# Relative attention: the shifted position scores and the row maxima, one head at a time

## The chip, the cores and the metric

The kernel runs on the eight cores of one Trainium2 chip. The batch of 32 sequences is split, four to a core; nothing passes between cores. The metric is the device time of the slowest core in microseconds (us). Three runs of the kernel before took 274.01, 275.28 and 275.68 us; the median is 275.28 us.

## The reference, cut to what matters

Four blocks follow each other on x of 128 tokens by 256 channels: cross attention with 16 heads, a "ragged" attention with 8 heads, a decayed sum, and at last relative attention with 16 heads and a mixture of 32 experts. The change touches the softmax of the relative attention alone:

```
ac  = einsum('bihd,bjhd->bhij', q, k)              # content scores, 128 x 128 a head
bd  = einsum('bihd,phd->bhip', q, p)[.., i, i-j+S-1] # position scores, shifted row by row
att = softmax((ac + bd) * scale)                   # needs the maximum of each row
out = einsum('bhij,bjhd->bihd', att, v) @ wo
```

After it come a layernorm, a router that keeps 4 of the 32 experts, and for each expert two products, relu(x2 @ keys) and h @ values, the second added with the gate of the token.

## The kernel before, in words

A core works on 12 steps: cross, ragged and relative attention for each of its four sequences. A step has units of four heads (four units in cross and relative, two in ragged), so there are 16 relative units on a core. A score tile of four heads is 128 partitions by 512 fp32 columns and fills one PSUM bank.

A relative unit goes like this. TensorE multiplies queries with the table of positions (L790), ScalarE copies the products to SBUF (L992), SyncE stores them to memory and loads them back shifted by a row each (L589, L599), into `rel_shifted`, called `bd` in the code. TensorE makes the content scores in a bank (`scores`, L793, matmul on L813). VectorE adds the two in `add_shifted` (L1186, the add on L1190), in place in `bd`, and then takes the row maxima of the four heads, negated, in `maxima` (L1192, L1197). ScalarE computes the exponentials and their sums head by head (`exps`, L994, L1001). TensorE transposes the probabilities (L824), VectorE or ScalarE copies them out (L1208, L1008), TensorE multiplies with the values (L836).

The experts are taken two at a time, for two sequences at a time. TensorE makes the hidden layer (L898, 12 matmuls), ScalarE its high part (L1053), VectorE its low part (L1266), TensorE the outputs (L919, 12 matmuls for two experts), VectorE adds them with the gate (L1279, four instructions). The experts of the first two sequences begin while the last relative units are still open.

The order on every engine is fixed at build time: `timetable` simulates the stages with costs and urgencies and writes a list for each engine, in which `shift` (L1186) and `max` (L1192) are two stages of VectorE. Engines then meet through semaphores. `scores` waits until the last user of its bank has been read: relative units alternate between banks 0 and 1 in the first two sequences and all use bank 0 in the last two. `neg_max` has two buffers, so the maxima of a unit wait for the exponentials of the unit two before (`probs_ready`).

Of the kernel before, what the change touches and what calls it, by code (L numbers as in the profile page):

```python
# [19 lines left out]
ACT = mybir.ActivationFunctionType  # L20
ALU = mybir.AluOpType
AX = mybir.AxisListType.X
# [34 lines left out]
def step(layer, b):  # L57

    return SEQUENCE.index((layer, b)) if (layer, b) in SEQUENCE else -1


def kind(n):
    return SEQUENCE[n][0]


def batch(n):
    return SEQUENCE[n][1]
# [7 lines left out]
def units(n):  # L75

    return 2 if kind(n) == RAGGED else 4


def unit_index(n, u):  # L80

    return sum(units(i) for i in range(n)) + u
# [4 lines left out]
DIRECT = [kind(n) != RELATIVE for n in range(STEPS) for u in range(units(n))]  # L87
FIRST_STACK = unit_index(step(RELATIVE, 0), 0)
# [10 lines left out]
def score_banks(k):  # L99

    if DIRECT[k]:
        return ((0, 1), (6, 7))[k % 2]
    return (k % 2,) if k < unit_index(LATE, 0) else (0,)
# [27 lines left out]
def last_scores(k):  # L131

    return max((j for j in range(k) if not set(score_banks(j)).isdisjoint(score_banks(k))), default=-1)
# [4 lines left out]
    return max((j for j in range(k) if bank(j, *i) == bank(k, *i)), default=-1)  # L138


HASTE = [-6000, 0, 2000, 1000, -6000, 0, 6000, -6000, 3000, 1000, 2000, 4000]

EXPERTS = ("hidden", "hid_high", "hid_low", "outputs", "added")
# [32 lines left out]
def timetable():  # L176
# [158 lines left out]

    urgency = {key: way[key] + (0 if key[0] in EXPERTS + WEIGHTS else HASTE[key[1]]) + STAGE_HASTE.get(key[0], 0) for key in stages}
    moved = 16500
# [37 lines left out]
def members(n, u):  # L375

    if kind(n) == RELATIVE:
        t, p = u // 2, u % 2
        return [(r, t, p, 8 * t + 2 * r + p) for r in range(GROUPS)]
    if kind(n) == CROSS:  # L380
        t, pair = u // 2, u % 2
        return [(2 * pair + side, t, p, 8 * t + 4 * pair + 2 * side + p) for p in range(2) for side in range(2)]
    return [(2 * side + p, u, p, 4 * u + 2 * side + p) for p in range(2) for side in range(2)]
# [12 lines left out]
def wait(eng, sem, value):  # L396

    if value > 0:
        eng.wait_ge(sem, value)
# [19 lines left out]
def build(nc, a, out):  # L419
    with ExitStack() as ctx:  # L420
        def sb(name, shape, dt=F32):
            return ctx.enter_context(nc.sbuf_tensor(name, shape, dt))

        def sem(name):
            return ctx.enter_context(nc.semaphore(name))

        def sems(name, n):
            return [sem(f"{name}{i}") for i in range(n)]
# [26 lines left out]
        sums, rec = sb("sums", [P, B, 16]), sb("rec", [P, B, 16])  # L455
# [8 lines left out]
        pr, prT = sb("probs", [P, 2, 4, S]), sb("probsT", [P, 2, 4, S])  # L464
        nmax = sb("neg_max", [P, 2, 4])
        rel_new, bd = sb("rel_rows", [P, 2, 4, RELP]), sb("rel_shifted", [P, 4, 4, S])
# [23 lines left out]
        banks = [psum[:, i] for i in range(8)]  # L490
# [9 lines left out]
        def copied(eng, k):  # L500

            wait(eng, pT_copied_act, sum(ON_ACT[:max(0, k + 1)]))
            wait(eng, pT_copied_dve, max(0, k + 1) - sum(ON_ACT[:max(0, k + 1)]))

        def score_view(k):

            width = 4 // len(score_banks(k))
            return psum[:, score_banks(k)[0]:score_banks(k)[-1] + 1, 0:width * S].rearrange("p a (h s) -> p a h s", h=width)

        def score_part(k, i):  # L510

            return psum[:, score_banks(k)[i % len(score_banks(k))], i // len(score_banks(k)) * S:(i // len(score_banks(k)) + 1) * S]
# [18 lines left out]
        v_done, v_copied = sem("v_done"), sem("v_copied")  # L531
        squared, decayed_done, decayed_copied = sem("squared"), sem("decayed_done"), sem("decayed_copied")
        rel_done, rel_copied = sem("rel_done"), sem("rel_copied")
        rel_summed = sem("rel_summed")
        rel_stored, rel_loaded = sems("rel_stored", 4), sems("rel_loaded", 4)
        scores_done, max_ready, probs_ready = sem("scores_done"), sem("max_ready"), sem("probs_ready")
        pT_done, pT_copied_act, pT_copied_dve, heads_done = sem("pT_done"), sem("pT_copied_act"), sem("pT_copied_dve"), sem("heads_done")
# [13 lines left out]
        with nc.Block() as block:  # L551
# [147 lines left out]
            def _(pe):  # L699
# [74 lines left out]
                def half(p):  # L774

                    return slice(p * (P // 2), (p + 1) * (P // 2))
# [16 lines left out]
                def scores(n, u):  # L793
                    k, b = unit_index(n, u), batch(n)

                    user = last_scores(k)
                    if user >= 0 and not DIRECT[user]:
                        pe.wait_ge(rel_summed, user - FIRST_STACK + 1)
                    elif user >= 0:
                        pe.wait_ge(probs_ready, user + 1)  # L800
                    if kind(n) != RELATIVE:
                        pe.wait_ge(placed, n + 1)
                        height = 32 if kind(n) == CROSS else 64
                        for i, (r, t, p, h) in enumerate(members(n, u)):
                            rows = slice(32 * r // height * height, (32 * r // height + 1) * height)
                            ins = nc.tensor.matmul(score_part(k, i), q_own[rows, n % 2, p, t, :], k_all[rows, n % 2, t, :], start=True, stop=True)  # L806
                        ins.then_inc(scores_done, 1)
                        return
                    if k and DIRECT[k - 1]:
                        copied(pe, k - 1)  # L810
                    pe.wait_ge(stack_filled, PICKS * (b + 1))
                    for i, (r, t, p, h) in enumerate(members(n, u)):
                        ins = nc.tensor.matmul(score_part(k, i), stack[half(p), b % STACKS, 0, r, t, :], stack[half(p), b % STACKS, 1, r, t, :], start=True, stop=True)  # L813
                    ins.then_inc(scores_done, 1)
# [88 lines left out]
                def outputs(q, j):  # L903
# [13 lines left out]
                    for t in range(GB):  # L917
                        for i, (hp, vp) in enumerate(passes):
# [3 lines left out]

                stage = dict(input_T=lambda n, u: input_T(n), qk=lambda n, u: queries_keys(n), v=lambda n, u: project_values(n), decayed=lambda b, u: decayed_sums(b),
                             positions=lambda n, u: positions(), pick=pick_terms, rel=rel_products, scores=scores, transpose=transposes, values=values,
                             inverse_T=lambda n, u: inverse_T(n), out=lambda n, u: output(n), expert_T=lambda n, u: expert_input_T(n), logits=lambda n, u: logits(n),
                             hidden=lambda q, u: hidden(q), outputs=outputs)
# [4 lines left out]
            def _(act):  # L931
# [62 lines left out]
                def exps(n, u):  # L994
                    k, b = unit_index(n, u), batch(n)
                    act.wait_ge(max_ready, k + 1)

                    wait(act, pT_done, k - 1)
                    for i, (r, t, p, h) in enumerate(members(n, u)):
                        own_scores = score_part(k, i) if DIRECT[k] else bd[:, u, i, :]  # L1000
                        ins = nc.scalar.activation(pr[:, k % 2, i, :], own_scores, ACT.Exp, bias=nmax[:, k % 2, i:i + 1], accum_out=sums[:, b, h:h + 1])  # L1001
                    ins.then_inc(probs_ready, 1)

                def copy_pT(n, u):
# [58 lines left out]
            def _(dve):  # L1063
# [114 lines left out]
                def low_parts(n):  # L1178
# [4 lines left out]
                        ins = nc.vector.tensor_tensor(lo, ps, hi, ALU.subtract)  # L1183
                    ins.then_inc(qk_split, 1)

                def add_shifted(n, u):  # L1186
                    k, b = unit_index(n, u), batch(n)
                    dve.wait_ge(scores_done, k + 1)
                    dve.wait_ge(rel_loaded[u], 16 * (b + 1))
                    nc.vector.tensor_tensor(bd[:, u], banks[score_banks(k)[0]].rearrange("p (h s) -> p h s", h=4), bd[:, u], ALU.add).then_inc(rel_summed, 1)  # L1190

                def maxima(n, u):  # L1192
                    k = unit_index(n, u)
                    wait(dve, probs_ready, k - 1)
                    if not DIRECT[k]:
                        dve.wait_ge(rel_summed, k - FIRST_STACK + 1)
                        nc.vector.tensor_reduce(nmax[:, k % 2], bd[:, u], AX, ALU.max, negate=True).then_inc(max_ready, 1)  # L1197
                        return
                    dve.wait_ge(scores_done, k + 1)

                    at = nmax[:, k % 2].rearrange("p (h a) -> p a h", a=len(score_banks(k)))
                    nc.vector.tensor_reduce(at, score_view(k), AX, ALU.max, negate=True).then_inc(max_ready, 1)  # L1202
# [144 lines left out]
```

## Time and profile before

| | us |
|---|---|
| median of 3 runs | 275.28 |
| profiled execution, its own time | 275.6 |
| its span on the slowest core (core 4) | 273.8 |
| spans of the eight cores | 266.5 to 273.8 |
| TensorE busy | 238.3 (87%) |
| VectorE busy | 212.2 (78%) |
| ScalarE busy | 153.1 (56%) |
| GpSimd busy | 109.9 (40%) |

The span runs from the first to the last instruction; the profiled execution took 1.8 us more than its span. Busy time is an average over stages. The relative units lie between 117 and 205 us on core 4, the experts between 166 and the end. What counts is which engine, transfer or wait ends last in a stretch.

### The profile page before, as it was taken

What the parts mean: (1) busy time and instruction counts of PE and PEld (TensorE: products, weight loads), DVE (VectorE), ACT (ScalarE), POOL (GpSimd) and SP (SyncE); (2) the same over time, 40 slices, a digit from 0 to 9 for tenths busy, and PEclk for the clock granted to TensorE, in tenths of its full rate; (3) what the DMA queues carried; (4) which work ended last, traced back from release to release, by engine and by line L of the source; (5) the groups of instructions that cost most, each with busy time, mean ns of one, the idle gap of its engine ahead of it and who ended that gap; (6) DMA issues with size and microseconds to landing.
All of it is one profiled execution on the core that took longest, in us unless ns stands there. A gap on an engine that the chain in (4) does not pass through costs nothing.

```text
span 273.8 us, 6188 instructions; the slowest of 8 cores (266.5 to 273.8 us)
## 1 busy us (share of the span) xinstructions
PE 238.3 (87%) x2008; PEld 184.5 (67%) x2008; DVE 212.2 (78%) x562; ACT 153.1 (56%) x535; POOL 109.9 (40%) x156
## 2 busy tenths in 40 slices
PE   0578999997979867979869879999999999999993
PEld 0556876775767656645545746778787789888882
DVE  1267558788898986878876556897998999988886
ACT  2055569797648737779988587572641151221210
POOL 4037699999988996797620010000000200000000
PEclk9999999999989989999995699999999999999999
DMA  7999656530513222576664055544000001000001
GB/s 121 298 241 280 206 116 178 145 79 23 134 43 114 73 82 78 160 218 206 156 219 152 12 192 147 168 151 143 12 2 4 0 2 41 0 0 4 2 0 38
DMA packets 29214, 29.01 MB, mean 106 GB/s; under 512 B 2176, under 2 KB 25984, under 8 KB 29056
## 3 DMA queue, kind: packets, MB, share of 16 engines
q1 hardware_dynamic: 28752, 28.55, 36.4%
q8 instruction: 17, 0.28, 0.4%
q14 instruction: 13, 0.11, 0.2%
q10 hardware_dynamic: 432, 0.08, 0.1%
HBM read 19.18 MB, written 9.44 MB: 105 GB/s over the span
## 4 chain that ended last, share of the span: by engine, by line
PE 46%; DVE 17%; issue 10%; ACT 10%; POOL 8%; DMA 6%; DVEq 0%; SPq 0%; ACTq 0%
PE bank L898 12%; PE bank L919 11%; PE bank L724 7%; ACT probs L1001 5%; PE bank L806 3%; DVE t L1279 3%; PE bank L824 3%; DMA ctxT<-in_ctxT 3%; DMA rel_shifted<-rel_scratch 2%; POOL keys_lo L668 2%; PE bank L836 2%; DVE q_own L1266 2%; DVE probsT L1208 1%; POOL vals_staged L661 1%; DMA rel_scratch<-rel_rows 1%
## 5 line engine op out<-in xcount | busy, mean ns | idle before, releaser
L1279 DVE SCALAR_TENSOR_TENSOR t<-bank,gate,t 128x256 f32<-128x256 f32 x124 | 52.5, 476 | 4.8 <-PE bank L919 4.6
L1053 ACT ACTIVATE q_own<-bank 128x512 f16<-128x512 f32 x32 | 19.0, 595 | 54.7 <-PE bank L919 33.4
L919 PE MATMUL bank<-vals_hi,q_own 128*128 128x256 f16 x256 | 47.7, 273 | 0.4 <-DVE q_own L1266 0.3
L638 POOL TENSOR_TENSOR var<-mean_var,eps 128x1 f32<-128x1 f32 x28 | 6.7, 238 | 97.4 <-DVE mean_var L1098 97.2
L1001 ACT ACTIVATE probs<-bank,neg_max 128x128 f32<-128x128 f32 x96 | 33.7, 364 | 19.5 <-DVE neg_max L1202 18.5
L919 PE MATMUL bank<-vals_lo,q_own 128*128 128x256 f16 x128 | 34.9, 273 | 0.0
L824 PE MATMUL bank<-shape_constants,probs 128*128 128x128 f32 x160 | 26.4, 290 | 4.3 <-DVE probsT L1208 2.3
L1001 ACT ACTIVATE probs<-rel_shifted,neg_max 128x128 f32<-128x128 f32 x64 | 24.8, 393 | 6.4 <-DVE neg_max L1197 6.4
L919 PEld LDWEIGHTS bank<-vals_hi,q_own 128*128 128x128 f16 x256 | 25.1, 98 | 4.0 <-DVE q_own L1266 0.6
L898 PE MATMUL bank<-x2T_hi,keys_hi 128*128 128x256 f16 x128 | 24.4, 272 | 1.3 <-DVE q_own L1266 1.3
L824 PEld LDWEIGHTS bank<-shape_constants,probs 128*128 128x128 f32 x160 | 19.0, 148 | 9.6 <-issue 4.3
L1208 DVE COPY probsT<-bank 128x512 f32<-128x512 f32 x28 | 19.1, 683 | 7.4 <-PE bank L824 6.5
L898 PE MATMUL bank<-x2T_hi,keys_lo 128*128 128x256 f16 x128 | 24.4, 273 | 0.0
L898 PE MATMUL bank<-x2T_lo,keys_hi 128*128 128x256 f16 x128 | 24.4, 272 | 0.0
L1266 DVE SCALAR_TENSOR_TENSOR q_own<-bank,q_own 128x512 f16<-128x512 f32 x32 | 21.9, 683 | 2.4 <-ACT q_own L1053 2.2
L1202 DVE TENSOR_REDUCE neg_max<-bank 128x4 f32<-128x512 f32 x24 | 16.4, 687 | 9.2 <-PE bank L806 8.9
L806 PE MATMUL bank<-k_all,q_own 32*128 32x128 f32 (+1 forms) x192 | 17.0, 326 | 3.7 <-DVE k_all L1176 3.7
L836 PE MATMUL bank<-probsT,v 128*32 128x128 f32 x320 | 20.0, 285 | 0.3 <-DVE probsT L1208 0.2
L1001 ACT ACTIVATION_READ_ACCUMULATOR probs<-bank,neg_max 128x1 f32 x96 | 19.5, 203 | 0.0
L806 PEld LDWEIGHTS bank<-k_all,q_own 32*128 32x128 f32 (+1 forms) x192 | 12.6, 209 | 8.8 <-issue 6.2
L640 POOL TENSOR_TENSOR rstd<-var,minushalf 128x1 f32<-128x1 f32 x28 | 15.9, 568 | 2.2
L668 POOL TENSOR_TENSOR keys_lo<-keys_staged,keys_hi 128x512 f16<-128x512 f32 x12 | 14.4, 1203 | 2.1 <-ACT keys_hi L1033 2.1
(142 smaller groups left out, 532.1 us busy)
## 6 DMA issues: line engine op xcount, KB each, us to landing
rel_scratch<-rel_rows SPq DMA_DIRECT2D x8, 512.0 KB, 4.0
rel_shifted<-rel_scratch SPq DMA_DIRECT2D x16, 256.0 KB, 3.9
rel_scratch<-cross_weights SPq DMA_DIRECT2D x8, 512.0 KB, 4.0
keys_staged<-in_keys SPq DMA_DIRECT2D x24, 128.0 KB, 3.0
vals_staged<-in_values SPq DMA_DIRECT2D x12, 256.0 KB, 4.2
cross_weights<-in_cross_weights SPq DMA_DIRECT2D x2, 512.0 KB, 8.4
ragged_weights<-in_ragged_weights SPq DMA_DIRECT2D x1, 1024.0 KB, 15.4
relative_weights<-in_relative_weights SPq DMA_DIRECT2D x2, 512.0 KB, 6.4
```

What stands on the lines that cost most here:

```text
L668: nc.gpsimd.tensor_tensor(lo, scaled_w, hi, ALU.subtract).then_inc(lo_split, 1)
L724: ins = nc.tensor.matmul(ps[:, t, :], w[:, k, t * P:(t + 1) * P], src[:, k, :], start=(k == 0), stop=(k == KT - 1))
L806: ins = nc.tensor.matmul(score_part(k, i), q_own[rows, n % 2, p, t, :], k_all[rows, n % 2, t, :], start=True, stop=True)
L824: ins = nc.tensor.transpose(banks[pT_bank(k)][:, i * S:(i + 1) * S], pr[:, k % 2, i, :], m["ident"])
L836: ins = nc.tensor.matmul(psY[32 * r:32 * r + 32, t, :], v[:, b, side, t * P + 32 * r:t * P + 32 * r + 32], prT[:, k % 2, i, :], start=(sid ...
L898: ins = nc.tensor.matmul(banks[hidden_bank(q)][:, j * width:(j + 1) * width], keys[kp][:, k, CHUNK * c + j, :], x2p[xp][:, k, group * widt ...
L919: ins = nc.tensor.matmul(banks[bank][:, t * D:(t + 1) * D], hT[q % 2][hp][:, j * width + t * P:j * width + (t + 1) * P], vals[vp][:, e, :] ...
L1001: ins = nc.scalar.activation(pr[:, k % 2, i, :], own_scores, ACT.Exp, bias=nmax[:, k % 2, i:i + 1], accum_out=sums[:, b, h:h + 1])
L1053: nc.scalar.activation(hT[q % 2][0][:], banks[hidden_bank(q)], ACT.Relu).then_inc(h_hi, 1)
L1208: nc.vector.tensor_copy(prT[:, k % 2], banks[pT_bank(k)].rearrange("p (h s) -> p h s", h=4)).then_inc(pT_copied_dve, 1)
L1266: nc.vector.scalar_tensor_tensor(hT[q % 2][1][:], banks[hidden_bank(q)], 0.0, hT[q % 2][0][:], ALU.max, ALU.subtract).then_inc(h_ready, 1)
L1279: nc.vector.scalar_tensor_tensor(acc[:, b], part, own, acc[:, b], ALU.mult, ALU.add).then_inc(y_added, 1)
```

## The change

The add over four heads (one instruction of 128x512) and the maximum over four heads (another) are replaced by four instructions of 128x128, one a head. Each of the four computes `-(score + shifted)`, writes it over `bd`, and gives the least value of each row, which is the negated maximum. Two of the four stand in the stage `shift`, two in the stage `max`. The exponentials of relative units read the negated scores and so use a scale of -1. The semaphore `rel_summed` is gone: the next user of the score bank on TensorE now waits for the maxima. The wait for the exponentials of the unit two before moves from `max` to the front of `shift`.

```diff
@@ scores (TensorE) @@
                     if user >= 0 and not DIRECT[user]:
-                        pe.wait_ge(rel_summed, user - FIRST_STACK + 1)
+                        pe.wait_ge(max_ready, user + 1)
@@ exps (ScalarE) @@
-  ... nc.scalar.activation(pr[:, k % 2, i, :], own_scores, ACT.Exp, bias=nmax[:, k % 2, i:i + 1], accum_out=sums[:, b, h:h + 1])
+  ... nc.scalar.activation(pr[:, k % 2, i, :], own_scores, ACT.Exp, scale=1.0 if DIRECT[k] else -1.0, bias=nmax[:, k % 2, i:i + 1], accum_out=sums[:, b, h:h + 1])
@@ VectorE @@
+                def sum_and_least(n, u, i):
+                    k = unit_index(n, u)
+                    return nc.vector.tensor_tensor_reduce(bd[:, u, i], score_part(k, i), bd[:, u, i], -1.0, FAR, ALU.add, ALU.min, nmax[:, k % 2, i:i + 1])
 
                 def add_shifted(n, u):
                     k, b = unit_index(n, u), batch(n)
+                    wait(dve, probs_ready, k - 1)
                     dve.wait_ge(scores_done, k + 1)
                     dve.wait_ge(rel_loaded[u], 16 * (b + 1))
-                    nc.vector.tensor_tensor(bd[:, u], banks[...], bd[:, u], ALU.add).then_inc(rel_summed, 1)
+                    sum_and_least(n, u, 0)
+                    sum_and_least(n, u, 1)
 
                 def maxima(n, u):
                     k = unit_index(n, u)
+                    if not DIRECT[k]:
+                        sum_and_least(n, u, 2)
+                        sum_and_least(n, u, 3).then_inc(max_ready, 1)
+                        return
                     wait(dve, probs_ready, k - 1)
-                    if not DIRECT[k]:
-                        dve.wait_ge(rel_summed, k - FIRST_STACK + 1)
-                        nc.vector.tensor_reduce(nmax[:, k % 2], bd[:, u], AX, ALU.max, negate=True).then_inc(max_ready, 1)
-                        return
```

The costs of the stages in `timetable`, and so the order on every engine, stay as they are.

## Rows read from the trace of the kernel before

**Rows 1.** Windows, 20 us of the expert stage: engines' busy us, clock, DMA share, GB/s.
```profile
240.00:260.00 20.00, 20.00 (x186) 17.91 (x185) 17.12 (x39) 4.78 (x8) 0.00 (x0) 1.00 0.01 2
```

**Rows 2.** Page, costliest groups: busy, mean ns of one | idle before, releaser.
```profile
L1001 ACT ACTIVATE probs<-rel_shifted,neg_max 128x128 f32<-128x128 f32 x64 | 24.8, 393 | 6.4 <-DVE neg_max L1197 6.4
```

**Rows 3.** Waits of TensorE and ScalarE from 141 to 145 us: total, times, longest.
```profile
PE bank L824 <- ACT probs L1001: 1.2, 1, 1.2
...
ACT probs L1001 <- DVE neg_max L1197: 1.2, 1, 1.2
```

**Rows 4.** Waits of TensorE and ScalarE from 170 to 182 us.
```profile
PE bank L790 <- ACT cross_weights L992: 0.3, 1, 0.3
PE bank L790 <- ACT rel_rows L992: 0.3, 1, 0.3
PE bank L824 <- ACT probs L1001: 0.2, 1, 0.2
...
ACT probs L1001 <- DVE neg_max L1197: 3.6, 2, 2.3
```

**Rows 5.** Windows: the three rounds of experts with a relative unit in each.
```profile
189.59:193.08 3.49, 3.13 (x31) 2.52 (x30) 3.39 (x8) 1.31 (x5) 0.00 (x0) 1.00 0.29 75
193.08:196.63 3.55, 3.32 (x30) 2.75 (x31) 3.45 (x8) 2.24 (x11) 0.00 (x0) 1.00 0.00 0
196.63:200.18 3.55, 3.35 (x40) 2.65 (x41) 3.45 (x8) 2.09 (x9) 0.00 (x0) 1.00 0.02 5
```

**Rows 6.** Timeline of VectorE, round of 190.87: start us, us, instruction.
```profile
190.87 0.68 DVE L1190 TENSOR_TENSOR rel_shifted<-bank,rel_shifted 128x512 f32<-128x512 f32 x1
191.65 0.69 DVE L1197 TENSOR_REDUCE neg_max<-rel_shifted 128x4 f32<-128x512 f32 x1
192.25 0.68 DVE L1266 SCALAR_TENSOR_TENSOR q_own<-bank,q_own 128x512 f16<-128x512 f32 x1
```

**Rows 7.** Timeline of VectorE, the unit at 140.39.
```profile
140.39 0.69 DVE L1190 TENSOR_TENSOR rel_shifted<-bank,rel_shifted 128x512 f32<-128x512 f32 x1 [1.28 <-DMA rel_shifted<-rel_scratch]
141.19 0.69 DVE L1197 TENSOR_REDUCE neg_max<-rel_shifted 128x4 f32<-128x512 f32 x1
141.79 0.40 DVE L1106 TENSOR_SCALAR xn<-aux_all,mean_var,rstd 128x256 f32<-128x256 f32 x1
```

**Rows 8.** Timeline of VectorE, two passes of 128x128 and the next instruction.
```profile
50.46 0.47 DVE L1162 TENSOR_TENSOR v<-bank,rows 128x128 f32<-128x128 f32 x2
50.86 0.68 DVE L1202 TENSOR_REDUCE neg_max<-bank 128x4 f32<-128x512 f32 x1
```

**Rows 9.** Timeline of VectorE, the nearest instruction pair with an internal state.
```profile
169.08 0.09 DVE L1260 MATCH_VALUE_LOAD rest<-top,sel 128x8 f32 x1
...
169.16 0.18 DVE L1260 MATCH_REPLACE8 rest<-top,sel 128x32 f32<-128x32 f32 x1
```

**Rows 10.** Groups of VectorE by form, a pass of one column.
```profile
L1090 DVE TENSOR_SCALAR moe_gate<-tanh_gates 128x1 f32<-128x1 f32 x1 | 0.1, 148 | 0.0
```

**Rows 11.** Timeline of ScalarE, exponentials with their sums.
```profile
142.22 0.19 ACT L1001 ACTIVATION_READ_ACCUMULATOR probs<-rel_shifted,neg_max 128x1 f32 x1
142.31 0.39 ACT L1001 ACTIVATE probs<-rel_shifted,neg_max 128x128 f32<-128x128 f32 x1
```

**Rows 12.** Timeline of TensorE, content scores and what follows them.
```profile
130.14 0.40 PE L813 MATMUL bank<-qk_stack 64*128 64x128 f16 x4
130.87 2.02 PE L724 MATMUL bank<-xnT,relative_weights 128*128 128x128 f32 x16 [0.33 <-ACT xnT L952]
```

**Rows 13.** Timeline of ScalarE and VectorE, end of a unit's exponentials, add two units on.
```profile
193.83 0.19 ACT L1001 ACTIVATION_READ_ACCUMULATOR probs<-rel_shifted,neg_max 128x1 f32 x1
...
197.97 0.68 DVE L1190 TENSOR_TENSOR rel_shifted<-bank,rel_shifted 128x512 f32<-128x512 f32 x1
```

**Rows 14.** Windows and timeline of TensorE: the stretch at the lower clock.
```profile
148.00:155.00 7.00, 6.72 (x32) 5.83 (x32) 4.23 (x16) 4.58 (x22) 0.00 (x0) 0.50 0.16 41
...
151.13 3.75 PE L724 MATMUL bank<-xnT,relative_weights 128*128 128x128 f32 x16 [0.28 <-ACT xnT L952]
```

More of the change, by code:

```diff
@@ L138, in last_in_bank @@
     return max((j for j in range(k) if bank(j, *i) == bank(k, *i)), default=-1)
+FAR = 3.0e38
 HASTE = [-6000, 0, 2000, 1000, -6000, 0, 6000, -6000, 3000, 1000, 2000, 4000]
@@ L533, in build @@
         rel_done, rel_copied = sem("rel_done"), sem("rel_copied")
-        rel_summed = sem("rel_summed")
         rel_stored, rel_loaded = sems("rel_stored", 4), sems("rel_loaded", 4)
@@ L1000, in exps @@
                         own_scores = score_part(k, i) if DIRECT[k] else bd[:, u, i, :]
-                        ins = nc.scalar.activation(pr[:, k % 2, i, :], own_scores, ACT.Exp, bias=nmax[:, k % 2, i:i + 1], accum_out=sums[:, b, h:h + 1])
+                        ins = nc.scalar.activation(pr[:, k % 2, i, :], own_scores, ACT.Exp, scale=1.0 if DIRECT[k] else -1.0, bias=nmax[:, k % 2, i:i + 1], accum_out=sums[:, b, h:h + 1])
                     ins.then_inc(probs_ready, 1)
@@ L1184, in low_parts @@
                     ins.then_inc(qk_split, 1)
+                def sum_and_least(n, u, i):
+                    k = unit_index(n, u)
+                    return nc.vector.tensor_tensor_reduce(bd[:, u, i], score_part(k, i), bd[:, u, i], -1.0, FAR, ALU.add, ALU.min, nmax[:, k % 2, i:i + 1])
                 def add_shifted(n, u):
                     k, b = unit_index(n, u), batch(n)
+                    wait(dve, probs_ready, k - 1)
                     dve.wait_ge(scores_done, k + 1)
                     dve.wait_ge(rel_loaded[u], 16 * (b + 1))
-                    nc.vector.tensor_tensor(bd[:, u], banks[score_banks(k)[0]].rearrange("p (h s) -> p h s", h=4), bd[:, u], ALU.add).then_inc(rel_summed, 1)
+                    sum_and_least(n, u, 0)
+                    sum_and_least(n, u, 1)
                 def maxima(n, u):
                     k = unit_index(n, u)
+                    if not DIRECT[k]:
+                        sum_and_least(n, u, 2)
+                        sum_and_least(n, u, 3).then_inc(max_ready, 1)
+                        return
                     wait(dve, probs_ready, k - 1)
-                    if not DIRECT[k]:
-                        dve.wait_ge(rel_summed, k - FIRST_STACK + 1)
-                        nc.vector.tensor_reduce(nmax[:, k % 2], bd[:, u], AX, ALU.max, negate=True).then_inc(max_ready, 1)
-                        return
                     dve.wait_ge(scores_done, k + 1)
```

## The prediction

> **What bounds the kernel now.** I read the windows first. From about 206 us to the end TensorE never rests: 20.00 us busy of 20.00, at the full clock, and VectorE follows with 17.12 [rows 1]. Nothing that VectorE does before 206 us can shorten that stage; it can only make it begin earlier. So the question is how much earlier TensorE leaves the stretch from 117 to 206 us, where the 16 relative units are.
>
> Next come the waits. A unit's add and maximum are on the path when somebody waits for them. ScalarE waited for the maxima before the exponentials of six of the 16 units, 6.4 us in all [rows 2]. For the other ten, the exponentials were held by ScalarE's own queue, by a transfer or by the scores. Where such a wait reaches TensorE it can be worth something, and it does so in three places. At 141 to 145 us TensorE waited 1.2 us for exponentials that had waited 1.2 us for a maximum [rows 3]. At 170 to 182 us it waited 0.3, 0.3 and 0.2 us for ScalarE, which had waited 3.6 us for two maxima [rows 4]. From 189.59 to 200.18 us there are three rounds of experts with a relative unit in each. VectorE is busy for 3.39 to 3.45 of 3.5 us and TensorE for 3.13 to 3.35 [rows 5], so here VectorE is the bound by its own occupancy. Row by row the add starts at 190.87, the maximum at 191.65 and the low part of the experts' hidden layer, on which TensorE waits, at 192.25, one right behind the other [rows 6]. TensorE's idle time in these rounds, 0.36 + 0.23 + 0.20 = 0.79 us [rows 5], is all that a faster unit can give back there.
>
> **What is removed.** A unit's two passes are each about 0.69 us long, and what counts is when the next instruction starts. The maximum starts 141.19 - 140.39 = 0.80 us after the add, since it waits for the add's result, and the next instruction starts 141.79 - 141.19 = 0.60 us after the maximum [rows 7]; in the round at 190.87 these are 0.78 and 0.60 [rows 6]. So a unit holds VectorE for 1.38 us, and its maxima are ready 1.49 us after it starts (141.19 + 0.69 - 140.39).
>
> **What is added.** Four passes of 128x128 from a PSUM bank and SBUF. The nearest row is the addition of the value bias, the same operands' places and size: two of them, then the next instruction 50.86 - 50.46 = 0.40 us after the first, so 0.20 us each [rows 8]. The fused pass has no row here: it also keeps a running minimum and must hand it over. If that costs nothing, a head takes 0.20 us and a unit 0.80; this is the lower end. If the hand-over is an instruction of its own, three rows bound it. VectorE's load of match values, also an instruction that moves only an internal state, is followed 0.08 us later (169.16 - 169.08) [rows 9]. A pass of one column lasts 148 ns [rows 10]. ScalarE has this very thing, a read of the accumulator after each exponential: 0.19 us long, of which the next exponential waits for 0.09 (142.31 - 142.22) [rows 11]. I take 0.08 to 0.09, as the first is on the same engine and the second is the same operation: 0.285 us a head, 1.14 us a unit. For the upper end no pass overlaps its read: 0.27 us (0.47 - 0.20) [rows 8] plus the 0.19 us of ScalarE's read, 0.46 a head, 1.84 a unit.
>
> By my value a unit gives VectorE back 1.38 - 1.14 = 0.24 us, and its maxima are ready after 3 x 0.285 + 0.27 + 0.08 = 1.2 us, 0.3 sooner. The wait of the maximum for its own engine's add is gone, which is most of the gain: (0.80 - 0.60) of it.
>
> The Trainium skill, "VectorE: DVE Perf Modes", section "The DRAIN you can't avoid", holds that the next Vector instruction doesn't start until the pipeline is empty, and its rules for kernel authors advise to minimise the number of instructions rather than fuse. This trace does not bear out the first for independent passes: 0.20 us from start to start of passes that last 0.27 [rows 8]. Taken literally, with its (N+151)/0.96 ns, the four passes and four reads of one column would be 4 x (291 + 158) ns = 1.80 us against 2 x 691 ns = 1.38, an estimate from that page alone; by it the change loses 0.42 us a unit.
>
> **What is moved.** TensorE's next scores in the same bank now wait for the end of the unit, not for its add: 0.5 us later (1.2 against 0.68). In the first two sequences the next user is two units on, and the scores at 130.14 are the clearest case, since they stood waiting for an add. They would start about 0.5 us later, at 130.65, take 0.4 and so hold the projections at 130.87 for some 0.2 us [rows 12]. But what happens at 131 doesn't set the time of the next unit that counts: a reload of shifted rows releases the add at 140.39 [rows 7]. In the rounds the next scores stand behind some 3.1 us of TensorE's own work [rows 5], more than the 1.2 us of a unit. I cost the moved bank at 0; its cover is TensorE's own work, and without it the cost is 0.5 us at a place. The wait for exponentials moved ahead of the add costs nothing: the tightest one ends at 194.02, for an add that starts at 197.97 [rows 13]. Behind that wait in VectorE's queue stands the whole of its list, but four microseconds of slack cover it. A scale of -1 in the exponential changes no size. No DMA is added. SyncE's reload for the next sequence follows the exponentials, so it can only move with them; the transfer that held the add at 140.39 for 1.28 us [rows 7] is behind ScalarE's copies and stays.
>
> **The sum**, against the profiled execution's 275.6 us (273.8 of span, 1.8 around it). At 141 us: the maxima 0.3 us sooner, of 1.2 that TensorE waited: 0.3. At 170 to 182: two units in a row at 0.24, of 0.8 that TensorE waited: 0.5. Three rounds at 0.24: 0.7, just under the 0.79 cap. The other ten units: 0. Total 1.5 us, 275.6 becomes 274.1. The profiled execution stands 0.3 above the median of 275.28, so the forecast is **273.8 us**.
>
> **The rivals.** (1) *The read doesn't overlap and a fused head costs more than the two old passes.* The place is the same six units, and the point that decides is 1.38 / 4 = 0.345 us a head, which is 0.145 us on top of the plain pass; a one-column pass lasts 0.148 [rows 10], right at it. With 0.27 + 0.15 = 0.42 a head a unit takes 1.68 us and loses 0.30; six units lose 1.8, and 275.28 becomes 277.1. At the upper end, 0.46 a head, six times 0.46 are 2.8: 278.1. For it: eight small instructions in place of two. Against it: the overlap of small passes and of ScalarE's reads [rows 8, 11]. The skill's rule above comes out here (six times 0.42 give 277.8, an estimate). Chance 0.2. (2) *The units get faster and nothing comes of it.* ScalarE's and TensorE's queues take over at 141 and at 170 to 182, and only part of the rounds is given back: a gain of 0 to 0.7, so 275 us. For it: at 170 to 182 TensorE waited for single copies of position rows, which have other inputs too [rows 4]. Chance 0.2. (3) *The hand-over is free, or the clock moves.* At 0.80 a unit the maxima come 0.6 us sooner at 141, the 0.8 of rows 4 and the 0.79 of rows 5 are all given back: 2.2 us, 273.1. Besides, TensorE ran at 1.2 GHz (granted 0.50) for the 7 us from 148 to 155, soon after it had stood idle for those 1.2 us; sixteen projections took 3.75 us there against 2.02 at 2.4 GHz [rows 12, 14]. A shorter gap before it may shift that stretch; if it vanished, some 2 us more would go, 271.5. It may as well fall on denser work. Chance 0.18. My forecast has 0.42.
>
> **How the numbers follow.** The likeliest case gives 273.8, with 273 to 274.6 as its own range. The range of 8 in 10 takes in rival 2 and most of rival 1 above, the free hand-over and part of the clock's return below: 271.9 to 277.5. One per cent is 2.75 us, about what a measurement of this kernel can tell from no change. Under 272.5 lie the better half of rival 3 and a little of the forecast with luck in the clock: 0.18. Over 278.0 lies the upper end of rival 1, with a lower clock in one more stretch: 0.12. The rest, 0.70, is within 1%.
>
> **What would show it.** Right: fused passes of about 0.28 us that start 0.28 to 0.29 us apart, the instruction after a unit 1.14 us after its start; rounds near 3.3 us in place of 3.55, with TensorE no longer idle for VectorE's low part; scores after 130 us later by half a microsecond with nothing behind them. Wrong: starts over 0.345 us apart, rounds longer than 3.55, TensorE waiting for the maxima before scores, a stretch at the lower clock elsewhere, or a span that differs though the stretch from 117 to 206 us doesn't.

## The result

Over 16 runs each, side by side, the median went from 274.95 to 272.36 us. The ratio is 0.9943, with a 95% interval of 0.9919 to 0.9967: 1.6 us less, 0.9 to 2.2. The medians lie 2.6 us apart because they include the few executions of either kernel that run several per cent longer with a lower granted clock on one die, which the ratios and all averages of spans below leave out. The forecast was 1.5 us less. It was right in sign and size, but three of its terms were not, and their errors cancelled by luck.

The page of the changed kernel, lines of its head and of its costliest groups (busy us, mean ns of one | idle before, releaser):

```profile
span 272.2 us, 6268 instructions; the slowest of 8 cores (267.4 to 272.2 us)
...
PE 237.6 (87%) x2008; PEld 183.9 (68%) x2008; DVE 206.2 (76%) x658; ACT 153.2 (56%) x535; POOL 109.7 (40%) x156
...
L1001 ACT ACTIVATE probs<-rel_shifted,neg_max 128x128 f32<-128x128 f32 x64 | 24.8, 396 | 3.7 <-DVE neg_max L1189 3.5
...
L1189 DVE CUSTOM_DVE_ANT_0 rel_shifted<-bank,rel_shifted 128x128 f32<-128x128 f32 x64 | 14.7, 284 | 3.2 <-DMA rel_shifted<-rel_scratch 3.2
```

VectorE has 96 instructions more (562 before) and 6 us less of busy time (212.2 before). ScalarE's idle time for the maxima fell from 6.4 [rows 2] to 3.5 us. The new passes stand on L1189. The groups of VectorE by form have their second half, which the page leaves out:

```profile
L1189 DVE DVE_READ_ACCUMULATOR2_ANT neg_max<- 128x1 f32 x64 | 5.2, 82 | 0.0
```

So the hand-over of the minimum is an instruction of its own, 82 ns long. What it costs is told by the starts. VectorE's timeline, start us, us, in a round of experts with a relative unit in it, and the instruction after the unit (the reads are left out here):

```profile
190.40 0.28 DVE L1189 CUSTOM_DVE_ANT_0 rel_shifted<-bank,rel_shifted 128x128 f32<-128x128 f32 x1
190.61 0.28 DVE L1189 CUSTOM_DVE_ANT_0 rel_shifted<-bank,rel_shifted 128x128 f32<-128x128 f32 x1
190.82 0.28 DVE L1189 CUSTOM_DVE_ANT_0 rel_shifted<-bank,rel_shifted 128x128 f32<-128x128 f32 x1
191.03 0.28 DVE L1189 CUSTOM_DVE_ANT_0 rel_shifted<-bank,rel_shifted 128x128 f32<-128x128 f32 x1
191.28 0.69 DVE L1273 SCALAR_TENSOR_TENSOR q_own<-bank,q_own 128x512 f16<-128x512 f32 x1
```

Passes start 0.21 us apart, as near as the plain additions of the same size (0.20) [rows 8]. The same is seen with the reads shown, at the first unit:

```profile
121.73 0.29 DVE L1189 CUSTOM_DVE_ANT_0 rel_shifted<-bank,rel_shifted 128x128 f32<-128x128 f32 x1 [0.87 <-DMA rel_shifted<-rel_scratch]
121.95 0.08 DVE L1189 DVE_READ_ACCUMULATOR2_ANT neg_max<- 128x1 f32 x1
121.95 0.29 DVE L1189 CUSTOM_DVE_ANT_0 rel_shifted<-bank,rel_shifted 128x128 f32<-128x128 f32 x1
```

The read and the next pass start together at 121.95: the read is hidden whole. A unit holds VectorE for 0.84 to 0.88 us (191.28 - 190.40) in place of 1.38, twice the saving that was forecast.

Where that went is clearest from the starts of the units. From each core's timeline of VectorE, in us, the medians over the eight cores of one profiled execution; from unit 9 on the cores agree within 0.02 (the last column within 0.4), before it they scatter by 0.8 to 3.3 us:

```
kernel                unit 1-5  5-9    9-11   11-12  12-13  13-14  14-15  15-16  16-end
before                16.07  17.01  14.16   4.95   5.39   9.59   3.55   3.55   75.70
changed               15.88  16.80  14.16   4.64   5.15   9.56   3.05   3.05   75.75
changed, once more    16.06  16.92  14.16   4.64   5.15   9.56   3.05   3.05   75.72
```

From unit 11 to the end this is 0.31 + 0.24 + 0.03 + 0.50 + 0.50 - 0.05 = 1.53 us, as much as the ratio gives. The granted clock was 1.00 on every core from unit 11 to 230 us in both kernels, so none of it is the clock's. Before the change TensorE stood idle once in each round of experts, each time for VectorE's low part of the hidden layer (L1266), never for the exponentials:

```profile
193.08 0.38 PE L898 MATMUL bank<-x2T_hi,keys_hi 128*128 128x256 f16 x2 [0.36 <-DVE q_own L1266]
196.63 0.38 PE L898 MATMUL bank<-x2T_hi,keys_hi 128*128 128x256 f16 x2 [0.23 <-DVE q_own L1266]
200.18 0.38 PE L898 MATMUL bank<-x2T_hi,keys_hi 128*128 128x256 f16 x2 [0.20 <-DVE q_own L1266]
```

Windows of two rounds in the changed kernel (the columns are those of rows 5) show why a round stops at 3.05:

```profile
187.00:190.05 3.05, 3.05 (x31) 2.48 (x29) 2.25 (x7) 0.60 (x1) 0.00 (x0) 1.00 0.33 89
190.05:193.11 3.06, 3.06 (x31) 2.49 (x29) 3.06 (x15) 2.25 (x9) 0.00 (x0) 1.00 0.00 0
```

TensorE is busy throughout, and in the second so is VectorE; the run on half the columns below tells which of them is the bound. Before, TensorE was busy for 3.13 and 3.32 us of the first two such rounds [rows 5], yet the same work fits into 3.05. The chain of waits (start us, us, what) now runs through TensorE alone there:

```profile
189.20 1.42 PE bank L898 x12
190.62 1.31 PE bank L919 x12
191.93 0.33 PE bank L813 x4
192.25 1.42 PE bank L898 x12
193.67 1.31 PE bank L919 x12
```

### The profile page after: what moved, and what is told of

It reads as the page before. It is cut to its first block, busy times and chain, and to the rows that moved or that the text cites. A ratio compares the mean times of both kernels' runs of the same rounds, so it can differ in the third digit from the quotient of the medians.

```text
span 272.2 us, 6268 instructions; the slowest of 8 cores (267.4 to 272.2 us)
## 1 busy us (share of the span) xinstructions
PE 237.6 (87%) x2008; PEld 183.9 (68%) x2008; DVE 206.2 (76%) x658; ACT 153.2 (56%) x535; POOL 109.7 (40%) x156
## 4 chain that ended last, share of the span: by engine, by line
PE 52%; DVE 13%; ACT 12%; issue 8%; POOL 7%; DMA 6%; SPq 0%; DVEq 0%; ACTq 0%
PE bank L898 14%; PE bank L919 13%; PE bank L724 6%; ACT probs L1001 6%; PE bank L824 4%; PE bank L806 3%; DMA ctxT<-in_ctxT 3%; PE bank L751 2%; DVE t L1286 2%; PE bank L836 2%; DMA rel_shifted<-rel_scratch 2%; DMA rel_scratch<-rel_rows 2%; PE bank L790 2%; PE bank L763 1%; PE bank L851 1%
## 5 line engine op out<-in xcount | busy, mean ns | idle before, releaser
L1189 DVE CUSTOM_DVE_ANT_0 rel_shifted<-bank,rel_shifted 128x128 f32<-128x128 f32 x64 | 14.7, 284 | 3.2 <-DMA rel_shifted<-rel_scratch 3.2
```

## The experiments

The theory: VectorE's time in a unit is what pays, where VectorE ends last, down to a floor that TensorE sets. The rivals: the gain came from elsewhere (the stretch before 170 us, the clock); or from the waits (of the maximum for the add, of ScalarE for the maxima) and not from the passes. Ratios are against the kernel before, with their 95% intervals.

**Where: the three rounds alone, and the other thirteen units alone.**

```diff
+FUSED = lambda k: k >= FIRST_STACK + 13      # the other kernel: k < FIRST_STACK + 13
 def add_shifted(n, u):
...
+    if not FUSED(k):
+        (the add over four heads, and in maxima the maximum over four heads)
...
```

> Fused passes only in the last three relative units (14 to 16, the three rounds of experts); the thirteen before keep the add of 512 and the maximum of 512. Theory: a round is as long as its longer engine, VectorE (1.38 + 0.60 + 1.57 = 3.55 us before, 3.01 with fused passes) or TensorE (3.05). The starts of units 14 to 15 and 15 to 16 come 3.05 us apart as with the whole change (3.55 before), the starts of 11 to 12 and 12 to 13 stay at 4.95 and 5.40 us. The time falls by 1.0 us, ratio 0.996. Rival (the gain comes from the stretch before 170 us or from the waits of ScalarE, and the rounds are given back later in TensorE's queue): ratio 1.000, though the rounds are shorter.

> The counterpart: fused passes in relative units 1 to 13, the old two passes in 14 to 16. Theory: 4.64 us from unit 11 to 12 and 5.15 from 12 to 13 (4.95 and 5.40 before), 3.55 in the rounds as before; the time falls by 0.5 to 0.6 us, ratio 0.998. The ten units before unit 11 are worth nothing: the median over cores from unit 1 to 11 stays within 0.4 us of 47.1. Rival: the first thirteen carry most of the gain of 1.6 us, ratio 0.995.

Measured: 272.90 us, ratio 0.9983 (0.9960 to 1.0006), and 273.42 us, 1.0005 (0.9978 to 1.0033). Unit starts:

```
kernel                unit 11-12  12-13  13-14  14-15  15-16  16-end
rounds alone             4.88   5.39   9.56   3.05   3.06   75.70
first thirteen alone     4.65   5.14   9.56   3.48   3.48   75.64
```

The rounds give their 0.50 us each with nothing fused before them, and the end follows: 16-end is unchanged. The first thirteen give theirs at 11 to 13 alone. From unit 11 to the end the two are 1.1 and 0.8 us shorter than before; the ratios, with intervals of 0.6 to 0.8 us to either side, agree with the first and hardly with the second. They go by the slowest core. Averaged over all eight cores, which scatters less, the spans were 0.67 and 0.54 us shorter, each to within 0.4: the thirteen units do gain, and the two add up to what the whole change gives by the same average, 1.02 us to within 0.4. All three averages lie 0.2 to 0.5 us below the gain from unit 11 on, so the stretch before unit 11 doesn't carry the gain; it may even have lost a few tenths, which its own scatter hides, and the cause of that is not shown. One surprise: the old passes here take 3.48 and 4.88 us, not 3.55 and 4.95. The moved wait below explains it.

**How much: two more passes in a unit, and half a pass.**

```diff
                     if not DIRECT[k]:
+                        for j in range(2):
+                            nc.vector.tensor_tensor(spare[:, j], score_part(k, j), m["ident"], ALU.add)
                         sum_and_least(n, u, 2)
...
```

The lines left out are the tile `spare` and a semaphore that keeps its writes in order.

```diff
-  tensor_tensor_reduce(bd[:, u, i], score_part(k, i), bd[:, u, i], ...
+  tensor_tensor_reduce(bd[:, u, i, 0:S // 2], score_part(k, i)[:, 0:S // 2], bd[:, u, i, 0:S // 2], ...
```

> The whole change, and in each relative unit two more passes of 128x128 (score plus a constant, written to a spare tile that nobody reads) between heads 2 and 3. Theory: VectorE's time is what counts. A unit holds it for 0.84 + 2 x 0.20 = 1.24 us, a round is 3.42 us, 0.37 over 3.05 and 0.13 under the 3.55 of before; unit 11 to 12 takes 4.64 + 0.25 to 0.40. Against before the time is 0.3 to 0.6 us shorter, ratio 0.998. Rival (what pays is the wait of the maximum for its own engine's add, gone whatever the passes cost): rounds stay at 3.05 to 3.15, ratio 0.994 as with the whole change.

> The whole change with each fused pass on 64 of its 128 columns, so that half of each score tile is neither added nor in the maxima. A pass takes 0.14 us in place of 0.21, a unit 0.56. Theory: the rounds are TensorE's now and stay at 3.05 us; unit 11 to 12 and 12 to 13 may fall by another 0.1 to 0.28 each; the time falls by at most 0.3 to 0.5 us below the changed kernel, ratio 0.993 against before. Rival (VectorE still bounds the rounds): 2.77 us a round, ratio 0.991 or less.

Measured: 273.29 us, ratio 0.9981 (0.9953 to 1.0009), and 272.32 us, 0.9960 (0.9937 to 0.9983).

```
kernel                unit 11-12  12-13  13-14  14-15  15-16  16-end
two more passes          4.80   5.39   9.56   3.41   3.41   75.57
half the columns         4.64   5.11   9.56   3.05   3.05   75.74
```

Two passes added put 0.36 us on a round, where the rival had expected 0 to 0.10: nearly the passes' own time, as VectorE's timeline of that kernel shows, the spare ones of 0.20 us between the fused ones of 0.21 (reads left out):

```profile
188.14 0.28 DVE L1191 CUSTOM_DVE_ANT_0 rel_shifted<-bank,rel_shifted 128x128 f32<-128x128 f32 x1
188.35 0.29 DVE L1191 CUSTOM_DVE_ANT_0 rel_shifted<-bank,rel_shifted 128x128 f32<-128x128 f32 x1
188.56 0.48 DVE L1206 TENSOR_TENSOR spare<-bank,shape_constants 128x128 f32<-128x128 f32 x2
188.96 0.28 DVE L1191 CUSTOM_DVE_ANT_0 rel_shifted<-bank,rel_shifted 128x128 f32<-128x128 f32 x1
```

With half the columns a unit takes 0.56 us, and nothing gets shorter but 12-13, by 0.04. VectorE now stands idle instead, waiting for ScalarE's high part, which waits for TensorE. Its timeline on core 0 (reads left out):

```profile
185.47 0.21 DVE L1189 CUSTOM_DVE_ANT_0 rel_shifted<-bank,rel_shifted 128x64 f32<-128x64 f32 x1
185.60 0.22 DVE L1189 CUSTOM_DVE_ANT_0 rel_shifted<-bank,rel_shifted 128x64 f32<-128x64 f32 x1
185.75 0.22 DVE L1189 CUSTOM_DVE_ANT_0 rel_shifted<-bank,rel_shifted 128x64 f32<-128x64 f32 x1
185.89 0.22 DVE L1189 CUSTOM_DVE_ANT_0 rel_shifted<-bank,rel_shifted 128x64 f32<-128x64 f32 x1
186.34 0.69 DVE L1273 SCALAR_TENSOR_TENSOR q_own<-bank,q_own 128x512 f16<-128x512 f32 x1 [0.22 <-ACT q_own L1053]
```

So 3.05 us is TensorE's floor. The 4.64 from unit 11 to 12 doesn't move with shorter passes either, and there the change has TensorE busy for 4.56 us (the window begins at the unit's first pass on the slowest core):

```profile
170.07:174.71 4.64, 4.56 (x38) 3.32 (x38) 4.45 (x18) 2.80 (x11) 0.00 (x0) 1.00 0.33 118
```

The expected gain over the change of up to 0.5 us was not there.

**ScalarE's wait for the maxima, head by head.**

```diff
                     for i, (r, t, p, h) in enumerate(members(n, u)):
+                        if not DIRECT[k]:
+                            act.wait_ge(head_ready, 4 * (k - FIRST_STACK) + i + 1)
...
```

Each of the four passes signals `head_ready`, and TensorE's next scores wait for the fourth signal.

> The whole change, and ScalarE waits head by head: each fused pass signals, and the exponential of a head starts when its own pass is done, not when all four are. VectorE's time is as after the change. Theory: where ScalarE waits for the maxima (three times, 3.5 us in all, after the change) it starts up to 0.63 us sooner, so unit 11 to 12 or 12 to 13 gains up to 0.3 us more where TensorE waits for the exponentials, the rounds stay at 3.05; ratio 0.992 to 0.994 against before. Rival (the maxima are no longer what ends last for the exponentials, or the signals of four passes cost time of their own): the same as after the change, 0.994, or 0.996.

> The change with ScalarE waiting head by head, once more. Theory: ScalarE's wait for the maxima is halved, and its next work waits for TensorE's products all the same; within 0.1 us of the change from unit 11 on, ratio the same as the change's to within 0.002. Rival (a better version): 0.002 or more below the change.

Measured: 0.9933 (0.9901 to 0.9965), and 0.9945 (0.9914 to 0.9976) in the repeat, where the change itself, measured beside it, had 0.9942 (0.9920 to 0.9965).

> The change itself, unaltered, as the yardstick of the three other kernels. 3.05 us a round, 4.64 us from unit 11 to 12; ratio 0.994.

ScalarE's waits from 112 to 206 us, with head by head and after the change (total, times, longest; the slowest core of each):

```profile
ACT probs L1005 <- DVE neg_max L1193: 1.7, 2, 1.2
```

```profile
ACT probs L1001 <- DVE neg_max L1189: 3.5, 3, 1.8
```

Half of the wait is gone and unit 12-13 is 5.11 in place of 5.15; the rest is the same. ScalarE's next work then waits for TensorE's products. These runs don't tell it from the change. In the rounds the rival that the wait of ScalarE carried the gain falls, as TensorE waited for no exponentials there before the change. Between units 11 and 13 it can have a part: before, TensorE waited 0.25 us for exponentials at 174.15, and after the change it has no such wait there. This run can't part the two, since it starts from fused passes.

**The plan.** The planner's costs for `shift` and `max` set to 420 ns each, so that all queues are reordered.

```diff
-  add("dve", "shift", n, u, 600, ...        add("dve", "max", n, u, 600, ...
+  add("dve", "shift", n, u, 420, ...        add("dve", "max", n, u, 420 if rel else 600, ...
```

> The whole change, and the build-time planner is told what the two stages now cost: 420 ns each in place of 600. The order on every engine changes. Theory: the chain has no free room that a better plan would find, as the rounds are TensorE's: ratio 0.993 to 0.996. Rival: the old order was fitted by urgencies to the old costs and a new one is worse by up to 1 per cent, ratio 1.00 to 1.005; or it is better, 0.990.

Measured: 279.86 us, ratio 1.0222 (1.0169 to 1.0276), worse than both. The new order makes 22.0 us pass between units 11 and 12 and then puts units 12 to 16 within 1.5 to 3.0 us of each other, so that they no longer lie one in a round of experts. The order had been fitted to 600 ns, by urgencies that stay; truer costs alone don't improve it.

**The waits: halves, and one wait moved.** Both start from the kernel before, without fusion.

```diff
-  nc.vector.tensor_tensor(bd[:, u], ...).then_inc(rel_summed, 1)                # 128x512
+  for j in (0, 2): nc.vector.tensor_tensor(bd[:, u, j:j + 2], ...).then_inc(rel_summed, 1)
-  nc.vector.tensor_reduce(nmax[:, k % 2], bd[:, u], ...)
+  for j in (0, 2):
+      dve.wait_ge(rel_summed, 2 * (k - FIRST_STACK) + 1 + j // 2)
+      ins = nc.vector.tensor_reduce(nmax[:, k % 2, j:j + 2], bd[:, u, j:j + 2], ...)
...
```

```diff
 def add_shifted(n, u):
+    wait(dve, probs_ready, k - 1)
...
 def maxima(n, u):
-    wait(dve, probs_ready, k - 1)             # of relative units alone
     dve.wait_ge(rel_summed, k - FIRST_STACK + 1)
```

> The kernel before with its two passes cut in halves of two heads and interleaved: add of heads 0 and 1, add of 2 and 3, maximum of 0 and 1, maximum of 2 and 3 (128x256 each), so that no maximum waits long for its own engine. No fusion. Theory: a pass of 256 columns takes about 0.33 us, a unit 4 x 0.33 = 1.32 to 1.34 in place of 1.38, a round 3.50 in place of 3.55: the time as before, ratio 0.999 to 1.000. Rival (the wait between the two passes was most of what the change gained, as the prediction had it): rounds of 3.35, ratio 0.998.

> The kernel before with one edit: the wait for the exponentials of the unit two before stands ahead of the add, as in the change, not between add and maximum. It was always met long before. Theory (a wait that is already met costs its own handling only where it stands behind a wait that is open, here the maximum's wait for the add): add to maximum falls from 0.79 to 0.72 us, a round from 3.55 to 3.48, unit 11 to 12 from 4.95 to 4.88; in all 0.2 us, ratio 0.999. Rival (a met wait costs nothing, and the 3.48 seen with old passes in other kernels came from something else): 0.79, 3.55 and 4.95, ratio 1.000.

Measured: 0.9998 (0.9964 to 1.0033), and 1.0006 (0.9978 to 1.0035).

```
kernel                unit 11-12  12-13  13-14  14-15  15-16  16-end
halves                   4.88   5.39   9.56   3.48   3.48   75.58
wait moved               4.88   5.41   9.56   3.48   3.48   75.64
```

In the halves no maximum waits for long (add 189.71, maximum 190.37, the next instruction 191.02: 1.31 us a unit), and a round gains 0.07 us. The stall between add and maximum, which the prediction took for most of the gain, is 0.78 - 0.60 = 0.18 us of the 0.50 by the starts [rows 6]. Avoiding it without fusion gives back only 0.07, as four passes of 256 columns take 1.31 us where two of 512 without a stall would take 1.20. The moved wait shows a smaller thing, in VectorE's timeline:

```profile
188.80 0.68 DVE L1191 TENSOR_TENSOR rel_shifted<-bank,rel_shifted 128x512 f32<-128x512 f32 x1
189.51 0.69 DVE L1199 TENSOR_REDUCE neg_max<-rel_shifted 128x4 f32<-128x512 f32 x1
190.12 0.68 DVE L1268 SCALAR_TENSOR_TENSOR q_own<-bank,q_own 128x512 f16<-128x512 f32 x1
```

Add to maximum is 0.71 us, where it was 0.78 to 0.80 [rows 6, 7]: a wait that had long been met cost 0.07 us in front of the maximum, next to the open one, and nothing ahead of the add, which starts 1.57 us after the four gated adds in both kernels (190.87 - 189.30 before, 188.80 - 187.23 here). The change moves that wait too, so 0.07 of its 0.50 us a round is this. It is also why old passes took 3.48 us in the kernels with a part of the units fused, which have that wait ahead of the add as well. At the end of the program 0.07 us in some places is below what the runs resolve.

**The bank handed over later.** The kernel before with one edit, twice.

```diff
                     if user >= 0 and not DIRECT[user]:
-                        pe.wait_ge(rel_summed, user - FIRST_STACK + 1)
+                        pe.wait_ge(max_ready, user + 1)
```

> The kernel before with one edit: TensorE's next scores in a bank wait for the maxima, not for the add, so the bank is handed over 0.8 us later. Theory: TensorE's own work covers it in the rounds (3.55 as before) and from unit 11 on; in the first two sequences TensorE idles before scores by 1 to 2 us in all, with little of it on the path: ratio 0.999 to 1.002. Rival: the handover is on the path in the first two sequences and cost the change part of its gain: unit 1 to 11 is 0.5 us longer, ratio 1.003.

> The kernel before with the score bank handed over after the maxima, once more. Theory A (the late handover is a real cost of about half the gain of the faster passes, in the first two sequences): ratio 1.003 to 1.005 again. Theory B (the 1.0047 was scatter, and TensorE's idle time before the scores is absorbed by what it waits for next): ratio 0.999 to 1.002, and the median over cores from unit 1 to 11 within 0.3 us of 47.1.

Measured: 1.0047 (1.0012 to 1.0082), and 1.0039 (1.0020 to 1.0058) in the repeat: 1.1 to 1.3 us slower for a handover 0.8 us later, by theory A of the repeat. Averaged over the eight cores the spans were 1.03 and 0.84 us longer, each to within 0.4. From unit 11 on every interval is that of the kernel before (4.94 or 4.95, 5.39, 9.58, 3.55, 3.55, 75.70). What changed is TensorE before its scores in the first two sequences. Its timeline on core 3 of the first of the two:

```profile
124.84 0.39 PE L813 MATMUL bank<-qk_stack 64*128 64x128 f16 x4 [0.75 <-DVE neg_max L1197]
131.32 0.39 PE L813 MATMUL bank<-qk_stack 64*128 64x128 f16 x4 [0.75 <-DVE neg_max L1197]
```

TensorE idled there for 1.0 to 2.9 us on every core of the two kernels; in the kernel before it did on two cores of eight. So the loss lies before unit 11. The single executions don't show in which stretch: unit 1 to 11 took 46.84 and 47.33 us against 47.16, and the cores scatter by more. That stays open.

## Why the prediction was right, and where not

**A unit before holds VectorE for 1.38 us**: right; two more passes, halves and moved wait each move the rounds by what the starts say.

**The price of a fused head, 0.285 us**: mis-sized, and with it the term of 0.24 us saved a unit. It was 0.21, the lower end of the bounds. The step that failed is the choice of 0.08 to 0.09 us for the hand-over, taken from the load of match values and from ScalarE's read [rows 9, 11]. VectorE's read is as long as they suggested (82 ns) but starts together with the next pass. A unit saved 0.50 to 0.54 us. The section "The DRAIN you can't avoid" of the Trainium skill's "VectorE: DVE Perf Modes" read literally, with a unit of 1.80 us as an estimate from that page, is contradicted: four passes and four reads took 0.84. Its own exception, that a next operation which is not held starts earlier, agrees with the starts. Rival 1 falls with it; its deciding point of 0.345 us a head was far off.

**"The wait of the maximum for the add is most of the gain"**: wrong. The stall was 0.18 of the 0.50 us a round, and 0.07 of that was the handling of the moved wait; halves without fusion gained 0.07. The larger part is 1.20 us of passes in place of 0.84 to 0.88: the second reading of 512 columns went.

**The rounds, 0.7 us under a cap of 0.79**: mis-sized. The cap was made from TensorE's busy column [rows 5], and that overstates its work: matmuls overlap and their ends are modelled, so the column counted 3.13 and 3.32 us in the first two rounds for work that fits in 3.05. The true room was 0.50 us in each of the first two periods, 1.0 in all, and they gave all of it. The third period, after unit 16, gave nothing: TensorE has the values of a unit besides, and 16-end stayed at 75.7.

**170 to 182 us, 0.5 us**: about right, 0.31 + 0.24, by another way than stated. A unit became 0.5 us shorter, not 0.24, and about half of that came through: with half the columns the intervals stay at 4.64 and 5.11, so VectorE's unit no longer sets them.

**141 us, 0.3 us**: not seen. Unit 5 to 9 took 16.80 and 16.92 us against 17.01, in a scatter of 0.8 to 2.9 us over the cores. The sum from unit 11 on leaves no more than a few tenths for it.

**The moved bank, costed at 0**: not safe. A handover 0.8 us later costs 0.4%. In the change it is 0.25 us later, not the 0.5 assumed (the fourth read of the unit begun at 121.73 ends at 122.66, so 0.93 us after the start, against 0.68 for the add), and TensorE idled before its scores for 0 to 2.4 us on the cores of the two profiled executions, for the maxima on L1189: a sign that the prediction had named for being wrong, and it came. How much of that loss the change pays was not measured, since no kernel hands over earlier with fused passes. The exponentials' **moved wait, costed at 0**: its slack held, and moving it was even worth 0.07 us a round.

**Rival 3**: its first half, the free hand-over, is what happened, but its time of 273.1 (2.2 us less) did not: it added up 0.6 at 141, 0.8 at 170 to 182 and 0.79 in the rounds, and the three gave about 0, 0.55 and 1.0. **Rival 2**: half true at 170 to 182 us and wrong on the sum, as the rounds alone gave 1.0 us, more than its 0 to 0.7.

**The lower clock.** The stretch at the lower clock near 150 us is there on all eight cores before, missing on three of eight in the changed kernel's profiled execution (their unit 5 to 9 took 15.8 to 16.2 us, the others 16.6 to 17.1), and there again on all eight when the change was run once more, with the same ratio, 0.9942. So the ratio is not put down to it.

So the forecast of 1.5 us was three terms, 0.3 + 0.5 + 0.7, where the runs show about 0 + 0.55 + 1.0. That the sums agree is luck: the unit saved twice what was forecast, the cap on the rounds was set too low, 170 to 182 us let half of the saving through, and at 141 us none can be seen.

## What to carry to other kernels

Read the price of a pass from start to start, and before believing in a saving, find the period that the other engine needs for the same work from a stretch where it runs without a break, not from its busy column: here that floor decided what came of the saving. When two passes become one, look at who was released between them; the release now comes later, and 0.8 us of it cost 0.4% here. A plan that was fitted to old costs doesn't get better by being told the new ones.

## What the runs showed of the hardware that was not expected

- A fused add and minimum of 128x128 (PSUM and SBUF in, SBUF out) is 284 ns long and starts 0.21 us after the one before it, though each is followed by a read of the minimum of 82 ns. The read and the next pass start together. On ScalarE the like read takes 0.09 us of its engine [rows 11].
- A semaphore wait that had long been met cost VectorE 0.07 us in front of an instruction with an open wait on its own engine's last result (0.78 to 0.71 us), and nothing in front of the add, which didn't stall (1.57 us from start to start with and without it).
- At 64 columns the fused passes start 0.14 us apart, at 128 columns 0.21.
